# Attention output without GpSimd: bias through TensorE, transposed router rows kept and turned back during a search, no barrier behind the heads

### What does this kernel compute?

```python
h = _layernorm(x) * (1 + ca) + sa
x = x + ga * attn(h)           # attn ends with  y @ Wo.T + bo
h = _layernorm(x) * (1 + cb) + sb
probs = softmax(h @ Wr)        # 8 experts, the best 2 of each token
for e in range(8):             # the 1280 tokens with the greatest gate
    vals, idx = top_k(g_masked, 1280)
    y = y.at[idx].add(g[:, None] * (relu(h[idx] @ W1[e]) @ W2[e]))
x = x + gb * y
```

### What was edited?

Seven edits.

1. Barrier 2 is gone on all engines. What it guarded has waits of its own: y transposes of row 0 wait for the head reads of their banks (`mix_read`) and for the sums of the heads they turn (`head_summed`, new); SP starts reloading x when head 30 is done.
2. `prepare_row` is gone. VectorE makes bo * ga for all four rows in one operation ahead of the sums of head 30, and Wo * ga in four between heads 30 and 31, into four buffers. ScalarE rounds bo * ga to a high part, VectorE subtracts for a low part behind head 31.
3. The bias comes by TensorE: ahead of each row's 16 output matmuls stand 8 of identity x bias part, 512 columns each, in banks 4 to 7.
4. `scale_rows` and `shift_rows` are gone. `h2T` has a buffer for each row, which already holds scaled and shifted h. During the search TensorE turns it back, four transposes a round (`rows_back`, 16 of them), and ScalarE copies them to the rows (`h2_rows`). The loop of the search on TensorE is written out.
5. ScalarE's exponential of row 3 comes right behind that of row 2, then the 16 copies, then the split of the first weights.
6. The first expert's low weights are made by VectorE: four pieces behind each half of the lane marks. GpSimd issues its first ten gathers without a break.
7. SP loads the constants `table` late instead of in head 3, and waits for all copies of a row before it writes that row to DRAM. Banks of the transposes and logits change.

```diff
-        h2T = region(IT + 2048, 2048).rearrange("p (c t) -> p c t", c=DC)
-        wo_gated = [region(KK0 + 512 * i, 512).rearrange("p (c n) -> p c n", c=DC) for i in range(2)]
+        h2T = [region(start, 2048).rearrange("p (c t) -> p c t", c=DC) for start in (R1, R1 + 2048, IT + 2048, IT)]
+        wo_gated = region(KK0, 4 * DC * D).rearrange("p (b c n) -> p b c n", b=B, c=DC)
...
-            stage_end(sp, 2)
+            sp.wait_ge(mix_psum, 5 + 4 * (HEADS - 1))
...
-                sp.wait_ge(h2_ready, b + 1)
+                sp.wait_ge(h2_ready, 4 * b + 4)
                 sp.dma_start(row_tiles[b, :, :, D:ROW], tile_view[:, :, b, 2 * D:WIDE]).then_inc(rows_out, 16)
...
-            weights_low(0, range(PIECES // 2))
...
-            gather(0, 0)
-            weights_low(0, range(PIECES // 2, PIECES))
-            for g in range(1, GROUPS):
+            for g in range(GROUPS):
                 gather(0, g)
...
+            def h2_rows(b):
+                for m in range(4):
+                    act.wait_ge(h2_psum, 4 * b + m + 1)
+                    copy(tile_view[:, 2 * m:2 * m + 2, b, 2 * D:3 * D],
+                         ps[:, 6 + m % 2].rearrange("p (t d) -> p t d", t=2)).then_inc(h2_ready, 1)
+
+            act.wait_ge(toep_low, HEADS)
+            copy(ident_r, ident[:]).then_inc(ident_ready, 1)
+            act.wait_ge(bo_ready, 1)
+            copy(bo_parts[0], bo_gated).then_inc(bo_high, 1)
...
-            exponentials(B - 2)
+            for b in (B - 2, B - 1):
+                exponentials(b)
+            for b in range(B):
+                h2_rows(b)
...
-            for s in range(2):
-                gate_and_sum(HEADS - 2 + s, s)
-            stage_end(dve, 2)
+            dve.wait_ge(mod_d_in, 16 * B)
+            dve.wait_ge(wo_in, 16)
+            tt(bo_gated, bias[:, 3 * D:4 * D].unsqueeze(1).to_broadcast([P, B, D]), mod_d[:, :, 0, :], ALU.mult).then_inc(bo_ready, 1)
+            gate_and_sum(HEADS - 2, 0)
+            for b in range(B):
+                tt(wo_gated[:, b], woT, mod_d[:, b, 0:1, :].to_broadcast([P, DC, D]), ALU.mult).then_inc(wo_ready, 1)
+            gate_and_sum(HEADS - 1, 1)
+            dve.wait_ge(head_summed, 4 * HEADS)
+            dve.wait_ge(bo_high, 1)
+            tt(bo_parts[1], bo_gated, bo_parts[0].bitcast(F32), ALU.subtract).then_inc(bo_low, 1)
...
-                scale_rows(b)
...
+            weights_low(range(PIECES // 2))
             dve.wait_ge(code_psum, 1)
...
+            weights_low(range(PIECES // 2, PIECES))
             dve.wait_ge(code_psum, 2)
...
+                    if b == 0:
+                        pe.wait_ge(mix_read, 4 * HEADS + g + 1)
+                        pe.wait_ge(head_summed, 4 * HEADS * (g // 2 + 1) // 2)
...
+                if b == 0:
+                    pe.wait_ge(ident_ready, 1)
+                    pe.wait_ge(bo_low, 1)
+                for a in range(4):
+                    for i, part in enumerate(bo_parts):
+                        mm(ps[:, 4 + a].rearrange("p (t d) -> p t d", t=2), ident_r,
+                           part[:, b:b + 1, :].to_broadcast([P, 2, D]), start=i == 0, stop=False)
...
-            with pe.Fori(0, BITS // 2) as i:
+            def rows_back(n):
+
+                b, m = n // 4, n % 4
+                if n >= 2:
+                    pe.wait_ge(h2_ready, n - 1)
+                for t in range(2):
+                    for dc in range(DC):
+                        last = transpose(ps[:, 6 + m % 2, t * D + dc * P:t * D + (dc + 1) * P],
+                                         h2T[b][:, dc, (2 * m + t) * P:(2 * m + t + 1) * P], ident[:])
+                last.then_inc(h2_psum, 1)
+
+            rows_back(0)
+            for i in range(BITS // 2):
                 pe.wait_ge(count_ready, i + 1)
                 mm(ps[:, 1, 0:3], group_ones[:], count[:], start=True, stop=True).then_inc(count_psum, 1)
+                rows_back(i + 1)
```

More of the change, by code:

```diff
@@ L188, in adaln_block @@
         yT = region(IT, 2048).rearrange("p (c t) -> p c t", c=DC)
-        h2T = region(IT + 2048, 2048).rearrange("p (c t) -> p c t", c=DC)
-        wo_gated = [region(KK0 + 512 * i, 512).rearrange("p (c n) -> p c n", c=DC) for i in range(2)]
-        bo_gated = [region(KK0 + 1024 + 256 * i, 256) for i in range(2)]
+        h2T = [region(start, 2048).rearrange("p (c t) -> p c t", c=DC) for start in (R1, R1 + 2048, IT + 2048, IT)]
+        wo_gated = region(KK0, 4 * DC * D).rearrange("p (b c n) -> p b c n", b=B, c=DC)
+        bo_gated = region(T0 + 2048, B * D).rearrange("p (b n) -> p b n", b=B)
+        bo_parts = [arena_r[:, start:start + B * D].rearrange("p (b n) -> p b n", b=B) for start in (T0 + 3072, T0 + 1024)]
+        ident_r = arena_r[:, WQ0 + 1024:WQ0 + 1024 + P]
         routing = region(MA0, 2048).rearrange("p (a t e) -> p a t e", a=8, t=TILES)
@@ L561, in _ @@
                                                 kv_parts[s][0][:, quarter].bitcast(F32), ALU.subtract).then_inc(kv_low, 1)
[L562 to L587, removed]
             def weights_low(e, pieces):
@@ L933, in gate_and_sum @@
                     nc.vector.tensor_reduce(qkv[:, tiles, bass.ds(h * NJ, NJ)],
[L934 removed]
+                                            qy[g], AX.X, ALU.add).then_inc(head_summed, 1)
             products(0, 0)
@@ L1124, in row_numbers, with weights_low @@
                 nc.vector.scalar_tensor_tensor(to_row[:, lo:hi], v, float(HALF_ROWS), none, ALU.add, ALU.add).then_inc(to_ready, 1)
+            def weights_low(pieces):
+                for piece in pieces:
+                    dve.wait_ge(w_high, piece + 1)
+                    tt(w_piece(0, 1, piece), raw_piece(0, piece), w_piece(0, 0, piece).bitcast(F32), ALU.subtract).then_inc(w_low, 1)
             mark_codes(code_0, 0, 0, BLOCKS)
@@ L1324, in attention_out @@
                 pe.wait_ge(yT_ready, 4 * b + 4)
-                pe.wait_ge(wo_ready, 2 * b + 1)
+                pe.wait_ge(wo_ready, b + 1)
                 if b >= 1:
                     pe.wait_ge(x2_ready, b)
+                else:
+                    pe.wait_ge(mix_read, 4 * HEADS + 8)
+                if b == 0:
+                    pe.wait_ge(ident_ready, 1)
[4 more added lines that the diff above has]
+                           part[:, b:b + 1, :].to_broadcast([P, 2, D]), start=i == 0, stop=False)
                 for tb in range(TB):
                     for cc in range(DC):
-                        last = mm(ps[:, tb // 2, (tb % 2) * D:(tb % 2 + 1) * D], yT[:, cc, tb * P:(tb + 1) * P],
-                                  wo_gated[b % 2][:, cc, :], start=cc == 0, stop=cc == DC - 1)
+                        last = mm(ps[:, 4 + tb // 2, (tb % 2) * D:(tb % 2 + 1) * D], yT[:, cc, tb * P:(tb + 1) * P],
+                                  wo_gated[:, b, cc, :], start=False, stop=tb % 2 == 1 and cc == DC - 1)
                 last.then_inc(attn_psum, 1)
```

37 lines of the change are left out of this document (15 added, 22 removed).

### What did one profiled run look like?

One profiled execution on the slowest core, in us unless ns is written; L12 is line 12 of the kernel. 1 busy time (PEld: TensorE's weight loads), 2 busy tenths in 40 slices (PEclk: granted clock), 3 DMA queues, 4 the chain that ended last, 5 costly groups with the idle time before them and its releaser, 6 DMA issues.

```text
span 1250.3 us, 16248 instructions
## 1 busy us (share of the span) xinstructions
PE 1115.6 (89%) x5424; PEld 921.0 (74%) x5424; DVE 820.1 (66%) x1466; ACT 406.8 (33%) x728; POOL 600.0 (48%) x428
## 2 busy tenths in 40 slices
PE   6999899579999999999885237999999999999996
PEld 4886334268888888887774136889898989898986
DVE  3664899479999999996579765544445444444443
ACT  3331122033333333331554001244444344344432
POOL 2230000077777777774634006385665656565622
PEclk9999999889999999999985556899999999999998
DMA  7200012154111111100543103464635444434322
GB/s 259 65 1 1 1 34 51 48 169 132 31 31 31 33 35 34 33 22 28 174 133 107 35 0 86 130 157 94 144 60 136 73 125 85 118 76 71 65 47 26
DMA packets 69357, 93.29 MB, mean 75 GB/s; under 512 B 5652, under 2 KB 57620, under 8 KB 69320
## 3 DMA queue, kind: packets, MB, share of 16 engines
q1 hardware_dynamic: 51304, 60.96, 15.6%
q0 software_dynamic: 18016, 31.86, 13.2%
HBM read 65.29 MB, written 23.31 MB: 71 GB/s over the span
## 4 chain that ended last, share of the span: by engine, by line
PE 76%; DVE 16%; issue 2%; ACT 2%; POOL 1%; DMA 1%; SPq 0%; DVEq 0%; ACTq 0%; POOLq 0%
PE ps L1306 26%; PE ps L1428 18%; PE ps L1444 12%; PE ps L1445 6%; DVE arena L365 6%; PE ps L1229 5%; DVE qkv L809 2%; PE ps L1410 1%; DVE arena L1051 1%; PE ps L1330 1%; PE ps L1264 1%; PE ps L1274 1%; DVE arena L809 1%; PE ps L1390 1%; DVE arena L373 1%
## 5 line engine op out<-in xcount | busy, mean ns | idle before, releaser
L1428 PE MATMUL ps<-arena_rounded,w_high 128*128 128x384 f32 (+1 forms) x768 | 211.9, 357 | 2.1 <-DVE arena_rounded L809 2.1
L560 POOL TENSOR_TENSOR kv_low<-arena,kv_high 128x512 fp32r<-128x512 f32 x128 | 186.1, 1483 | 38.7 <-ACT kv_high L641 38.7
L1306 PE MATMUL ps<-kv_high,toep_high 128*128 128x512 f32 (+1 forms) x512 | 193.7, 378 | 11.3 <-POOL kv_low L560 11.3
L1306 PE MATMUL ps<-kv_low,toep_high 128*128 128x512 f32 (+1 forms) x512 | 193.8, 378 | 0.0
L1306 PE MATMUL ps<-kv_high,toep_low 128*128 128x512 f32 (+1 forms) x512 | 193.0, 377 | 0.0
L1160 DVE SCALAR_TENSOR_TENSOR hidden_low<-ps,hidden_high 128x384 fp32r<-128x384 f32 (+1 forms) x192 | 115.6, 602 | 100.8 <-ACT hidden_high L778 100.5
L610 POOL DMA_INDIRECT out<-arena x80 | 126.2, 1578 | 101.6 <-DVE arena L809 94.2
L555 POOL TENSOR_TENSOR toep_low<-arena,toep_high 128x640 fp32r<-128x640 f32 x32 | 50.3, 1572 | 211.7 <-ACT toep_high L641 211.7
L1428 PEld LDWEIGHTS ps<-arena_rounded,w_high 128*128 128x128 f32 x768 | 141.2, 191 | 13.2 <-issue 2.5
L809 DVE TENSOR_TENSOR arena<-qkv 128x512 f32 (+1 forms) x128 | 136.7, 1126 | 18.1 <-SPq L333 18.1
L778 ACT ACTIVATE hidden_high<-ps 128x384 fp32r<-128x384 f32 (+1 forms) x192 | 101.3, 528 | 127.7 <-PE ps L1428 127.7
(11 more groups left out here) (175 smaller groups left out, 1919.9 us busy)
## 6 DMA issues: line engine op xcount, KB each, us to landing
arena<-ssm_scratch SPq DMA_DIRECT2D x32, 320.0 KB, 3.2
arena<-in_u SPq DMA_DIRECT2D x8, 1024.0 KB, 6.3
qkv<-in_w SPq DMA_DIRECT2D x16, 512.0 KB, 5.0
qkv<-in_w SPq DMA_DIRECT2D x8, 1024.0 KB, 8.7
row_scratch<-qkv SPq DMA_DIRECT2D x4, 1056.0 KB, 5.2
qkv<-arena SPq DMA_DIRECT2D x16, 256.0 KB, 3.4
row_scratch<-arena SPq DMA_DIRECT2D x4, 1024.0 KB, 6.3
out<-qkv SPq DMA_DIRECT2D x4, 1024.0 KB, 8.9
```

Of the source, the lines that this page charges most:

```text
L560: nc.gpsimd.tensor_tensor(kv_parts[s][1][:, quarter], kv_flat[s][:, quarter], kv_parts[s][0][:, quarter].bitcast(F32), ALU.subtract).then_ ...
L1306: last = mm(ps[:, 4 * s + g, (lo - 2 * g) * B * 64:BANK], toep_parts[s][a][:, o * P:(o + 1) * P], kv_parts[s][x][:, src], start=n == 0 and ...
L1428: last = mm(ps[:, f % 4, 0:width], w1_parts[q][a][:, dc * F + f * P:dc * F + (f + 1) * P], xeT_parts[x][dc][:, 0:width], start=dc == 0 and ...
```

### What were the times without the change?

| | us |
|---|---|
| median of 3 runs | 1251.91 (1250.43 to 1254.04) |
| the profiled execution | 1252.46 |
| its span, first to last instruction | 1250.3 |
| TensorE busy | 1115.6 (89%) |
| VectorE busy | 820.1 (66%) |
| GpSimd busy | 600.0 (48%) |
| ScalarE busy | 406.8 (33%) |
| mean granted clock of TensorE | 0.929 |

### Did it help?

Change in run time: -0.57%.

| | before | changed |
|---|---|---|
| median of 8 runs each, us | 1251.07 | 1244.69 (1243.84 to 1247.80) |
| ratio | | 0.9943 [0.9931, 0.9954] |
| profiled execution, its span | 1252.46, 1250.3 | 1244.56, 1242.6 |
| mean granted clock | 0.929 | 0.936 |

The change makes the kernel 7.1 us faster by the ratio (5.8 to 8.6), 6.4 by the medians. One run of the changed kernel, at 1332.61 us with a mean granted clock of 0.813, was disturbed and is no part of the ratio or of the range (without it the median is 1244.64).

The account below looks back on a forecast made before the run. TensorE was taken to bound up to row 3's output matmuls, then VectorE, held by GpSimd. Row 3's logits 5.54 us earlier, less 0.2 for the fourth gather, gave -5.3 from 1251.91: 1246.6 us, range 1241.8 to 1250.6.

Parts of the forecast that it names:

- the paragraph on the clock: Outputs 2 and 3: lower-clock stretches behind routers stay; 3.7 us more gained if neither meets them, 3.7 less if as much again is lost.
- Rival 1: Bias eats more: both outputs lose another 1.84 us to the lower clock, 1250.3 us; chance 0.16.
- rival 2: Outputs 2 and 3 escape the lower clock: 3.7 us more gained, 1242.9 us; chance 0.12.
- the prediction's own sign: The prediction is wrong if, among other signs, the granted clock in the outputs differs from 0.50 to 0.62.
- The barrier: Behind the heads: without barrier 2, output 0 begins 1.40 us earlier, at 591.57.
- The work put on VectorE ahead of the last head's sum: One operation of 1024 columns and four of 512, 3.42 us, fit into 3.78 us of waits; cost 0.
- scale_rows and shift_rows: With both gone, residual 3 starts only 2.70 us later and row 3's logits are taken up 5.54 us earlier.
- The rival that nothing moves: VectorE's own chain of choices makes it late; only two scale_rows behind residual 3 are saved: -1.7 us, 1250.2; chance 0.06.
- Turning h2 back: In the search: four transposes a round, 0.99 us, fit into TensorE's 2.15 us idle; cost 0.
- Rival 3: Transposes lift the clock in the search, halving the 0.59 us count matmul: 4.4 us more gained, 1242.2; chance 0.05.
- Rival 4: TensorE's queue lengthens the search's 15 rounds by 0.64 us each: 9.6 us added, 1256.2; chance 0.05.
- First weights: Behind the search: VectorE's pieces fit its waits; delay at the fourth gather taken as 0.2 us, possible 0 to 1.97.

Follow-up runs that it names:

- a_nobias: Changed kernel without TensorE's 32 bias matmuls (the parts of the bias are still made); 1239.81 us, ratio 0.9885 to the kernel before.
- a_barrier: Changed kernel with barrier 2 behind the heads put back on all five engines; 1245.26 us, ratio 0.9929 to the kernel before.
- b_noshift: Kernel before without GpSimd's shift_rows, scale_rows and all else kept; 1242.85 us, ratio 0.9911 to the kernel before.
- a_noback: Changed kernel without the transposes and copies that turn h2 back during the search; 1244.48 us, ratio 0.9939 to the kernel before.
- back_x3: Changed kernel with each transpose of the search made three times, 12 a round; 1242.59 us, ratio 0.9914 to the kernel before.
- a_weights_pool: Changed kernel with the first expert's low weights made by GpSimd again, around the first gathers; 1248.77 us, ratio 0.9970 to the kernel before.
- changed_again: The changed kernel measured again; 1245.07 us, ratio 0.9939 to the kernel before.
- b_noscale: Kernel before without VectorE's scale_rows, so that GpSimd's shifts start earlier; 1245.19 us, ratio 0.9935 to the kernel before.
- delay_4: Changed kernel with four more 512-column additions on VectorE ahead of the bias's low part; 1249.62 us, ratio 0.9977 to the kernel before.

### Why was the prediction right, and where not?

**The point that was followed.** The gates are turned at 681.99 instead of 686.85; measured from the last head matmul, 4.65 us earlier. Predicted were 5.54. By its steps, all counted from the last head matmul:

| step | predicted | measured |
|---|---|---|
| first bias matmul | 3.86 | 3.90 |
| h2 transposes of row 0 | 24.85 | 24.74 |
| output 3 ends | 65.00 | 66.23 |
| residual 3 | 65.22 | 66.27 |
| row 3's logits are taken up | 87.86 | 88.73 |
| from there to the gates | 5.74 | 5.76 |

**The step that failed** is in the paragraph on the clock: "Routers stay where they are, so I keep these stretches." The excess of 1.2 us at the end of output 3 is one operation. In the kernel before, row 1's router was

```profile
635.93 3.64 PE L1351 MATMUL ps<-wr_sb,arena 128*128 128x8 f32 x32
```

and it is 5.15 us at 638.04 now; from its start to the next work it takes 1.50 us more. It has moved 2.1 us later, and the clock falls under it. The bias matmuls, for which I feared this, cost what was put down. They do run at 0.50 (3.76 us instead of 2.11), but they take the place in the stretch of lower clock that the output matmuls had: outputs 2 and 3 fell from 9.23 and 8.84 to 7.31 and 7.13. Bias and output together are 1.64 and 1.86 us longer than output alone, against 1.84 predicted. Rival 1 had the right mechanism for the biases and missed that the outputs give it back; rival 2 had the outputs escape, and missed what takes their place. By the prediction's own sign (the clock in the outputs differs from 0.50 to 0.62) this part was wrong, and that it cost nothing is in part luck. a_nobias gave 6.40 us for all four, as was expected of it.

**The barrier** was right in size at its place (1.38 us), and a_barrier shows that this does not carry to the stage's end, where routers at another clock outweigh it. The work put on VectorE ahead of the last head's sum was mis-sized: 2.31 and 2.49 us, 4.80 together, not 3.42, the first held by GpSimd's splits as the prediction feared. That is more than the 3.78 us of waits that it counted, and still the last sum ends 1.96 us behind the start of the last head matmul, 1.95 before: VectorE caught up, so the 0 came out right by a working that was not.

**scale_rows and shift_rows** were the main term, and right. Residual 3 starts 0.04 us behind the output's end (0.22 predicted), no 64-column operation is held, and b_noshift shows that GpSimd's additions held VectorE and made the stage late. What `scale_rows` is worth by itself stays open within the 0.8 to 6.4 us of the two experiments. The rival that nothing moves is ruled out.

**Turning h2 back** costs 0, as said (a_noback). The rounds stay 2.73 us apart. Rival 3, that it lifts the clock, did not happen, and back_x3 shows it would have with more transposes; its price of 4.4 us was too high, since the count matmul falls to 0.39 us and not to half of 0.59. Rival 4, that the rounds grow, did not happen even with twelve; its sum adds 1.8 us to the four transposes where its words give 1.2, which would have come to 0.04 a round.

**First weights.** The 0.2 us for the fourth gather did not show: its issue again took 1.97 us, TensorE started on its rows 13.49 us behind the first row numbers against 13.45, and gates to expert is 81.14 against 81.24. "GpSimd's freed 4.9 us are off the path" was right for the place that they had, but I did not ask what they would cost at the place to which edit 5 moves them: 2.7 us in the trace (a_weights_pool).

**The sum** was 5.3 us, the result 6.4 to 7.1. It was too small although its main term was 0.9 too large. What it lacked is 2.7 us in the experts, which no step of it held. The two misses have opposite signs and partly cancel in the total, which is no merit of the sum. The table shows how this part behaves: 469.1 to 469.8 us in five executions (changed, changed_again, a_noback, a_weights_pool, b_noshift) and 471.5 to 473.0 in the others. In b_noscale, a_barrier and a_nobias the experts' matmuls are the same and the part takes 471.5 to 472.4. Edit 6 is not behind it either: a_weights_pool, with the later gathers of the kernel before, takes 469.8. So the 2.7 us are not earned by an edit's own work. That they are the clock is shown by the rows for before and changed and by the sums over the first 48 us; what sets the points at which it falls in a given execution stays open.

### What carries over to other kernels?

Where a small two-input operation of VectorE lasts as long as what GpSimd does beside it, price GpSimd's work by what it holds up and not by how idle GpSimd is, and look where it will stand after the change as well. A stage that TensorE passes partly at 1.2 GHz does not add up from terms: here a delay of 1.4 us (a_barrier) came with an end 1.4 us earlier and one of 2.4 (delay_4) with an end 1.3 later, so such a sum needs some 2 us on either side, and an experiment should be read at the stage's end as well as in the total. Work that can be given to an idle engine early (the bias, on the reloaded x) is cheaper than the same work on the engine that bounds.

### What did the runs show of the hardware?

- **GpSimd and VectorE hold each other for whole operations.** A 64-column subtraction of 0.23 us took 4.25 and ended with GpSimd's; a scan of 0.69 took 1.61, and GpSimd's addition of 4.5 took 6.29. All forms seen held are of two inputs in SBUF, or scans; VectorE's two-input operation with one input in PSUM, the residual, was not: 2.29 us at 600.36, beside GpSimd's multiplications of 512 and 256 columns. The Trainium skill (SBUF — State Buffer, SBUF: two separate sides) calls the port pair that the two share an exclusive lock, which whoever starts first keeps for the whole instruction; the ends that coincide here agree.
- **More work on TensorE made the program faster.** 128 useless transposes raised the clock over the search from 0.50 to 0.90 and saved 3.3 us in it.
- **The same instructions at other times.** Row 1's router took between 3.64 and 5.17 us, row 3's between 4.63 and 7.00, and the eight experts 469.1 to 473.0, for the most part by where the clock stood.
